# Second layer norm: centred tokens from matmuls, squares on ScalarE and one sum on VectorE, a relu on another engine, fewer unread matmuls

**Profile.** One profiled execution on the slowest core, in us unless ns is written; L12 is line 12 of the kernel. 1 busy time (PEld: TensorE's weight loads), 2 busy tenths in 40 slices (PEclk: granted clock), 3 DMA queues, 4 the chain that ended last, 5 costly groups with the idle time before them and its releaser, 6 DMA issues.

```text
span 298.9 us, 5550 instructions; the slowest of 8 cores (296.2 to 298.9 us)
## 1 busy us (share of the span) xinstructions
PE 261.9 (88%) x2115; PEld 172.2 (58%) x2115; DVE 215.5 (72%) x518; ACT 134.5 (45%) x256; POOL 69.1 (23%) x100
## 2 busy tenths in 40 slices
PE   1997969899998699996998888989999997999883
PEld 0434546655666355774676467668888654554541
DVE  2586699954988678878688966576778552579962
ACT  0048132654661425233234554447666520077882
POOL 8502000211211201221112020042222321134442
PEclk9997798999999799999799995779999999999998
DMA  6720000000000000000000000000000000000111
GB/s 164 192 54 2 0 1 0 2 0 2 1 0 0 2 0 2 2 0 0 2 0 0 2 2 1 3 0 2 4 0 2 3 2 0 0 3 23 48 39 54
DMA packets 3682, 4.62 MB, mean 15 GB/s; under 512 B 2246, under 2 KB 3303, under 8 KB 3607
## 3 DMA queue, kind: packets, MB, share of 16 engines
q1 hardware_dynamic: 3656, 4.27, 5.7%
HBM read 3.07 MB, written 1.20 MB: 14 GB/s over the span
## 4 chain that ended last, share of the span: by engine, by line
PE 48%; DVE 31%; issue 7%; ACT 5%; POOL 5%; DMA 2%; POOLq 0%; DVEq 0%; ACTq 0%
PE bank L685 11%; PE bank L597 7%; PE bank L757 6%; PE bank L786 6%; PE bank L775 5%; PE bank L664 3%; POOL trs L574 3%; DVE pl L1149 3%; DVE al L1286 2%; DVE exw L1277 2%; DMA x<-in_x 2%; DVE rx L1149 2%; DVE tst L1307 2%; PE bank L646 2%; DVE mx L1260 2%
## 5 line engine op out<-in xcount | busy, mean ns | idle before, releaser
L685 PE MATMUL bank<-qkh,wch 128*98 128x419 f16 x156 | 55.8, 358 | 0.1
L685 PE MATMUL bank<-qkl,wch 128*98 128x419 f16 x156 | 55.3, 354 | 0.0
L685 PE MATMUL bank<-qkh,wcl 128*98 128x419 f16 x156 | 55.1, 353 | 0.0
L568 POOL TENSOR_TENSOR qkl<-pl,qkh 128x465 f16<-128x465 f32 x18 | 19.5, 1084 | 107.9 <-ACT qkh L876 107.9
L1291 DVE TENSOR_TENSOR vl<-bank,vh 100x388 f16<-100x388 f32 x49 | 25.2, 558 | 11.6 <-ACT vh L876 11.4
L832 PE MATMUL bank<-w1t 96*128 96x384 bf16 x156 | 31.6, 326 | 0.0
L597 PE MATMUL bank<-x 96*128 96x512 bf16 x73 | 25.0, 498 | 6.5 <-DMA x<-in_x 6.5
L685 PEld LDWEIGHTS bank<-qkh,wch 128*98 128x98 f16 x156 | 20.2, 129 | 12.0 <-issue 3.1
L973 ACT ACTIVATE ex<-ex,sc 98x392 f32<-98x392 f32 x12 | 7.5, 623 | 40.3 <-DVE ex L1263 40.3
L685 PEld LDWEIGHTS bank<-qkh,wcl 128*98 128x98 f16 x156 | 20.2, 129 | 9.4
L685 PEld LDWEIGHTS bank<-qkl,wch 128*98 128x98 f16 x156 | 20.1, 129 | 7.7
(11 more groups left out here) (194 smaller groups left out, 539.6 us busy)
## 6 DMA issues: line engine op xcount, KB each, us to landing
out<-xo SPq DMA_DIRECT2D x7, 168.0 KB, 2.1
ah<-in_L_conv_w_dm SPq DMA_DIRECT2D x1, 600.2 KB
pl<-in_L_conv_w_dm SPq DMA_DIRECT2D x1, 600.2 KB, 13.0
x<-in_x SPq DMA_DIRECT2D x1, 504.0 KB, 5.6
x<-in_x SPq DMA_DIRECT2D x1, 336.0 KB, 6.2
x<-in_x SPq DMA_DIRECT2D x2, 168.0 KB, 7.1
ws<-in_L_ffn_W SPq DMA_DIRECT2D x2, 144.0 KB
ws<-in_L_conv_w_qkv SPq DMA_DIRECT2D x1, 108.0 KB
```

Source lines behind the costliest of these rows:

```text
L568: e.tensor_tensor(qkl[:, k, :], pl[:, k, :], qkh[:, k, :], ALU.subtract).then_inc(qk_lo, 1)
L685: last = e.matmul(conv_bank(gg), wt[:, weight(k, part), y * 2 * NO:(y + 1) * 2 * NO], rhs, start=(part == 0 and y == 0 and term == 0), sto ...
```

**Old kernel.**

| what | us |
|---|---|
| median of 3 runs (300.03 to 301.74) | 300.18 |
| the profiled execution | 300.61 |
| its span, slowest core | 298.9 |
| spans of its 8 cores | 296.2 to 298.9 |
| TensorE, VectorE, ScalarE, GpSimd busy in the span | 261.9, 215.5, 134.5, 69.1 |
| share of the chain that ended last: TensorE, VectorE, ScalarE, GpSimd, issue | 48%, 31%, 5%, 5%, 7% |

**Reference program.**

```python
x = x + conv_attention(group_norm(x))          # layer 0, (8, 96, 56, 56)
t = to_tokens(x)                               # (8, 3136, 96)
t = t + linear_attention(layer_norm(t)) @ Wff + bff
t = t + ffn(layer_norm(t))                     # the second layer norm, and the FFN behind it
x = from_tokens(t)

def layer_norm(v, eps=1e-5):                   # over the 96 channels of a token
    m = mean(v, -1); s = var(v, -1)
    return (v - m) / sqrt(s + eps)

def ffn(x):      # q_mul rounds to fp8 (5, 2), q_acc to fp16 (5, 10); W1 is 384 x 96, W2 96 x 384
    h = relu(q_acc(q_acc(q_mul(x) @ q_mul(W1).T) + q_mul(b1)))
    return q_acc(q_acc(q_mul(h) @ q_mul(W2).T) + q_mul(b2))
```

**Modification.** The tokens of the second layer norm come from four matmuls of the chunk with the matrix `cent` (1 - 1/96 on the diagonal, -1/96 elsewhere; made on GpSimd at the start) in the place of four transposes, so that what lands in PSUM has its mean taken off. ScalarE squares it, VectorE sums the squares over the channels, GpSimd scales the sum by 1/96 ahead of the eps and the power, and the normalising is one multiplication. Of the hidden parts' relus that of part 1 goes from ScalarE to VectorE. Each group of three unread matmuls of the slots becomes one of two.

```diff
@@ -102,8 +102,8 @@
         3: [("soft_max", UNITS - 1)], 4: [("soft_exp", UNITS - 1)], 6: [("probs", UNITS - 1), ("strip", 5)],
         8: [("strip", 6)]}
 
-SLOT = (("ln2_n", 1), ("warm", 3), ("attn", 0), ("hidden", 2, 0), ("warm", 3), ("ln2", 0), ("hidden", 2, 1),
-        ("hidden", 2, 2), ("warm", 3), ("ffn_out", 3), ("warm", 3), ("xq", 1), ("ffn_bias", 3))
+SLOT = (("ln2_n", 1), ("warm", 2), ("attn", 0), ("hidden", 2, 0), ("warm", 2), ("ln2", 0), ("hidden", 2, 1),
+        ("hidden", 2, 2), ("warm", 2), ("ffn_out", 3), ("warm", 2), ("xq", 1), ("ffn_bias", 3))
 
 
 def group_of_quad(q):
@@ -236,6 +236,7 @@
         wqt = sb("wqt", [C, CA])
         wf = sb("wf", [C, C])
         bfr = sb("bfr", [CA, C])
+        cent = sb("cent", [C, C])
         mask = sb("mask", [C, C])
         m_m = sb("m_m", [CA, C])
         w1t = sb("w1t", [C, FF * 128], BF16)
@@ -268,7 +269,8 @@
         tok = sb("tok", [PT, 2, 4, CA])
         thl = sb("thl", [PT, 2, 4, 2, 128], F16)
         q8 = sb("q8", [PT, 4, C], F8)
-        zn = sb("zn", [PT, 4, C])
+        zsq = sb("zsq", [PT, 4, C])
+        tss = sb("tss", [PT, 2, 4])
         h16 = sb("h16", [128, 2, CP], F16)
         h8 = sb("h8", [128, 2, FF, CP], F8)
         strip_buf = [t[:, :] for t in strips]
@@ -331,11 +333,11 @@
-        N_CONST_GN, N_CONST_QK, N_CONST, N_WIN, N_ALL = 3, 17, 23, 25, 28
+        N_CONST_GN, N_CONST_QK, N_CONST, N_WIN, N_ALL = 3, 17, 25, 27, 30
@@ -524,6 +526,9 @@
             const(e.memset(mask[:, :], float(LD) ** -0.5))
             blocks(mask, LD)
             const(e.memset(bfr[0:C, :], 0.0))
+            const(e.memset(cent[:, :], -1.0 / C))
+            const(e.affine_select(out=cent[:, :], in_=cent[:, :], compare_op=ALU.not_equal, fill=1.0 - 1.0 / C,
+                                  base=0, pattern=[[-1, C]], channel_multiplier=1))
             assert made[0] == N_CONST
 
             e.wait_ge(gn_var2, 1)
@@ -569,7 +574,11 @@
 
             def rstd(n):
                 e.wait_ge(mv_ok, n + 1)
-                e.tensor_scalar(trs[:, n % 2, :], tmv[:, n % 2, :, 1], 1e-5, None, ALU.add).then_inc(eps_ok, 1)
+                if n < NCH:
+                    e.tensor_scalar(trs[:, n % 2, :], tmv[:, n % 2, :, 1], 1e-5, None, ALU.add).then_inc(eps_ok, 1)
+                else:
+                    e.tensor_scalar(trs[:, n % 2, :], tss[:, (n - NCH) % 2, :], 1.0 / C, 1e-5, ALU.mult, ALU.add)\
+                     .then_inc(eps_ok, 1)
                 e.wait_ge(eps_ok, n + 1)
                 e.tensor_tensor(trs[:, n % 2, :], trs[:, n % 2, :], mhalf[0:PT, :], ALU.pow).then_inc(trs_ok, 1)
@@ -840,7 +849,10 @@
             def ln2(t):
                 e.wait_ge(t1_ok, t + 1)
                 e.wait_ge(xq_ok, max(t - 1, 0))
-                to_tokens(token_ps[t % 2], t).then_inc(t1_t, 1)
+                for k in range(4):
+                    last = e.matmul(token_ps[t % 2][0:PT, k * C:(k + 1) * C],
+                                    x1[:, t * CP + k * PT:t * CP + (k + 1) * PT], cent[:, :], start=True, stop=True)
+                last.then_inc(t1_t, 1)
 
             def xq_part(t):
                 e.wait_ge(q8_ok, t + 1)
@@ -1007,6 +1019,12 @@
                 e.wait_ge(gram_ok, t + 1)
                 copy(zx[0:CA, t * CP:(t + 1) * CP], tok_t_ps[0:CA, 0:CP]).then_inc(xt_t, 1)
 
+            def ln2(t):
+                e.wait_ge(t1_t, t + 1)
+                e.wait_ge(mv_ok, NCH + t)
+                e.activation(zsq[:, :, :], token_ps[t % 2][0:PT, 0:4 * C].rearrange("p (k c) -> p k c", c=C), ACT.Square)\
+                 .then_inc(zsq_ok, 1)
+
             def xq_part(t):
                 e.wait_ge(xq_t, t + 1)
                 if t >= 2:
@@ -1019,9 +1037,9 @@
                 e.wait_ge(h8_ok, max(f - 1, 0))
                 h = h16[:, f % 2, :]
                 copy(h, hid_ps[m][:, 0:CP]).then_inc(h16_ok, 1)
-                if m < FF - 1:
+                if m == 0:
                     e.wait_ge(h16_ok, f + 1)
-                    e.activation(h, h, ACT.Relu, bias=b1q[:, m:m + 1]).then_inc(h16b_ok, 1)
+                    e.activation(h, h, ACT.Relu, bias=b1q[:, 0:1]).then_inc(h16b_ok, 1)
 
             def ffn_out(t):
                 e.wait_ge(y_mm, t + 1)
@@ -1029,7 +1047,7 @@
                 copy(y16, y_ps[0:C, 0:CP]).then_inc(y16_ok, 1)
 
-                 "windows": windows, "value_sum": value_sum, "tok_split": tok_split, "gram": gram,
+                 "windows": windows, "value_sum": value_sum, "tok_split": tok_split, "gram": gram, "ln2": ln2,
                  "xq": xq_part, "hidden": hidden, "ffn_out": ffn_out})
 
         @block.vector
@@ -1352,19 +1370,16 @@
 
             def ln2(t):
                 e.wait_ge(t1_t, t + 1)
-                token_stats(NCH + t, token_ps[t % 2])
+                e.wait_ge(zsq_ok, t + 1)
+                e.tensor_reduce(tss[:, t % 2, :], zsq[:, :, :], axis=AX.X, op=ALU.add).then_inc(mv_ok, 1)
 
             def ln2_n(t):
 
                 bank = token_ps[t % 2][0:PT, 0:4 * C].rearrange("p (k c) -> p k c", c=C)
                 e.wait_ge(trs_ok, NCH + t + 1)
-                e.wait_ge(q8_ok, t)
                 n = (NCH + t) % 2
-                e.tensor_tensor(zn[:, :, :], bank, tmv[:, n, :, 0].unsqueeze(2).to_broadcast([PT, 4, C]), ALU.subtract)\
-                 .then_inc(zn_ok, 1)
-                e.wait_ge(zn_ok, t + 1)
                 e.wait_ge(xq_t, t)
-                e.tensor_tensor(q8[:, :, :], zn[:, :, :], trs[:, n, :].unsqueeze(2).to_broadcast([PT, 4, C]), ALU.mult,
+                e.tensor_tensor(q8[:, :, :], bank, trs[:, n, :].unsqueeze(2).to_broadcast([PT, 4, C]), ALU.mult,
                                 saturate=False)\
                  .then_inc(q8_ok, 1)
@@ -1373,13 +1388,12 @@
                 h = h16[:, f % 2, :]
                 if m == 0 and t >= 2:
                     e.wait_ge(y_mm, t - 1)
-                if m == FF - 1:
+                if m == 0:
+                    e.wait_ge(h16b_ok, t + 1)
+                else:
                     e.wait_ge(h16_ok, f + 1)
-                if m < FF - 1:
-                    e.wait_ge(h16b_ok, (FF - 1) * t + m + 1)
-                else:
                     e.tensor_scalar(h, h, b1q[:, m:m + 1], 0.0, ALU.add, ALU.max).then_inc(h16c_ok, 1)
-                    e.wait_ge(h16c_ok, t + 1)
+                    e.wait_ge(h16c_ok, (FF - 1) * t + m)
                 e.tensor_copy(h8[:, t % 2, m, :], h, saturate=False).then_inc(h8_ok, 1)
 
             def ffn_bias(t):
```

More of the change, by code:

```diff
@@ L322, in build @@
          gs_ok chain_mm chain_ok
-         attn_mm t1_ok t1_t zn_ok q8_ok xq_t xq_ok
+         attn_mm t1_ok t1_t zsq_ok q8_ok xq_t xq_ok
          hid_mm h16_ok h16b_ok h16c_ok h8_ok y_mm y16_ok y16b_ok o_ok out_ok0 out_ok1"""
@@ L333, in build @@
          gs_ok, chain_mm, chain_ok,
-         attn_mm, t1_ok, t1_t, zn_ok, q8_ok, xq_t, xq_ok,
+         attn_mm, t1_ok, t1_t, zsq_ok, q8_ok, xq_t, xq_ok,
          hid_mm, h16_ok, h16b_ok, h16c_ok, h8_ok, y_mm, y16_ok, y16b_ok, o_ok, out_ok0, out_ok1) = \
```

**After the run.** Faster: a run takes 1.6% less time than it did.

The changed kernel took 296.06 us (median of 4 runs, 294.62 to 296.44) against 300.56 us for the kernel before beside it (300.03 to 301.74). The ratio is 0.9839, with a 95% interval of 0.981 to 0.9868: 4.5 us or 1.6% faster. The profiled execution took 294.62 us, its slowest core 292.8 us.

What follows compares the result with a forecast made beforehand. The last 45 us were bound by the VectorE and GpSimd chain, TensorE nearly as full. Gains of 1.0 twice, 0.5, four times 0.2 and 0.6 made 3.9 us, discounted to 3.4: 296.8 us, range 293.6 to 300.2.

Steps and rivals of the forecast that it cites:

- The path: Last 45 us: waits run through VectorE and GpSimd, TensorE nearly as full; the chain gets 1.1 us less a chunk.
- The light slots: First two slots, more than half of TensorE's 4.20 us unread matmuls, follow the chain: 1.0 us gained each, the third 0.5.
- The full slots: Four full slots, held by TensorE and ScalarE, gain 0.2 us each; TensorE gives back only some 0.3 us a slot.
- The price of the turns: On TensorE the four turns, about 0.5 us today, were estimated double as true f32 products: 0.5 us more a slot.
- Stays even: ScalarE loses one relu of 0.67 us and gains a square put at no more than that.
- The drain: At the end, one normalising pass and a relu shorten the last chunk: 0.6 us gained.
- The discount: The summed gain of 3.9 us was cut to 3.4, since new waits on the square will eat some.
- the slower side: Granted clock falls to half level for a slot or two while f32 products are dearer: about 303 us; over 1% slower 0.08.
- the new constants: Two constants made on GpSimd at the start, expected to cost nothing.

**Why the prediction was right, and where its sum was not.**

**The main cause.** The last stage runs from the first residual addition (`attn` on VectorE) to the end. Its full slots are those in which every step has a chunk; in the light ones at its start the steps that lag behind have none yet. Before, each full slot was a loop of VectorE and GpSimd of 4.82 us (normalise, residual, cast, statistics, power); after, it is TensorE's queue of 4.16 us. TensorE's queue before stood at about 4.4 us, and ScalarE waited 0.57 us a slot for VectorE. The new norm by itself, with its dearer turns and its square, lifts TensorE's queue to 4.82 us and the loop through ScalarE to 5.00. Only the three parts together lower all three limits, and with any one left out most of the gain is gone:

| parts of the change present | kernel, us | ratio to before | stage, us |
|---|---|---|---|
| none | 300.56, 300.39, 300.46 | 1 | 45.67 |
| two unread matmuls | 300.57 | 1.0012 | 45.50 |
| relu moved, two unread matmuls | 300.91 | 1.0015 | 45.91 |
| norm | 301.82 | 1.0044 | 47.34 |
| norm, two unread matmuls | 299.92 | 0.9992 | 45.22 |
| norm, relu moved | 298.82 | 0.9961 | 44.50 |
| all three | 296.06 | 0.9839 | 40.96 |

With the old norm put back the gain is gone, with the relu put back 3.9 us of it, with the unread matmuls put back 2.8 us (3.5 in the stage). These sum to far over 4.5 us, which is what limits that stand side by side look like. The moved relu by itself was not measured.

**The path, right.** The prediction said that the stage follows the chain of VectorE and GpSimd, that it gets about 1.1 us a chunk shorter, and that TensorE and ScalarE then hold the full slots. The chain of waits before shows the loop, and the changed kernel has the sum at 0.55 us and one pass for two. The second light slot still follows that chain after the change and is 1.28 us shorter; a sum of squares made twice (0.55 us more) costs 0.46 us there and nothing in the last full slot, where TensorE's pieces fill the 4.16 us. It forecast 296.8 us in 293.6 to 300.2 and faster by over 1% as likeliest; measured were 296.06 us.

**The light slots, right in sum by errors that cancel.** It gave the first two slots 1.0 us each and the third 0.5. The distances between residual additions fell by 0.40, 1.28 and 0.91 us, 2.6 for 2.5. The first gave least because its path holds pieces that the prediction did not put on the chain: in the trace after, it goes from unread matmuls at 253.53 us to the turn with `cent` (0.77 us for 0.34), the square (0.49), the sum and the power. One unread matmul more costs 0.16 us there, and a second sum 0.46. In the next slot turn and square run beside other work, and nothing of them is paid.

**The full slots, the step that was mis-sized.** The prediction took TensorE as nearly full before, busy 4.63 of 4.90 us, with 0.3 us a slot to be had, and gave a full slot 0.2 us. Two full slots, measured between additions, gained 1.01 and 0.66 us. (The slot itself was 4.82 us; the stretch of 4.90 reached a little beyond it.) The busy time counts matmuls whose modelled ends overlap the next one. In the chain of waits each piece has the time it really holds the queue: an unread matmul 0.16 us and not the 0.20 of the busy sum, attention 0.75, hidden 0.57, output 0.57, turn back 0.20, transposes 0.34. With twelve unread ones that is about 1.96 + 0.75 + 0.57 + 0.57 + 0.20 + 0.34 = 4.4 us, an estimate for the old slot of 4.82: TensorE had 0.4 us of room before the change took anything off it. The kernel with three unread matmuls again bears it out, with slots of 4.81 us, 0.43 of which are the dearer turns. Before, the turn in the chain, and the wait in a full slot:

```profile
255.37 0.34 PE bank L792 x4
```

```profile
275.53 0.74 PE L857 MATMUL bank<-strip,w1t 96*128 96x448 fp8e5 x3 [0.27 <-ACT strip L1014]
```

The Trainium skill, Perfetto Trace Analysis, Identifying the Most-Contended Engine, warns of this figure: the busy share of matmuls is not a good measure of how close TensorE is to its roofline, since the instructions are pipelined. The trace agrees that it misleads: 4.63 us busy and about 4.4 held, by the estimate above.

**The price of the turns, right.** It estimated double for f32 products, 0.5 us more a slot. Four transposes hold TensorE 0.34 us and four products 0.77, 0.43 more. The busy time of the four transposes, 0.5 us, was again more than they held. The Trainium skill, FP8 and Floating Point Precision, TensorE Precision Notes, has true FP32 make four passes through the array. The trace agrees: the attention product, f32 with 448 columns, takes 0.75 us at the 2.4 GHz level, which is 1,800 cycles or four a column.

**ScalarE, right in its sum and wrong in its weight.** "Stays even" held: the square costs 0.49 us for a relu of 0.67. But the prediction gave the moved relu no part in the sum. With it put back the kernel took 299.92 us, because ScalarE, busy 3.81 of 4.90 us before, is in a loop with TensorE (fp8 copy, hidden products, unread matmuls, turn, square, copies and relu), and with the square and that relu in it the loop is 4.84 us.

**The drain, too high.** It gave 0.6 us to the drain, the work on the last chunk, and 0.2 to each of the two full slots behind the last addition, 1.0 in all. From the last addition to the end fell by 0.45 us in all.

**The discount and the slower side.** The discount from 3.9 to 3.4 us for new waits was not called for: the stage got 4.71 us shorter. So the forecast of 296.8 us for 296.06 is nearer than its terms were: the full slots were put too low and the drain too high. The clock did not fall; it is 1.00 in the slots shown, and its mean over the stage is 0.98 after and 0.97 before. That the new constants cost nothing at the start is not shown: GpSimd makes them from 11.86 to 12.44 us, where on the slowest core it still waits 1.27 us for VectorE afterwards, but on three of the eight cores no wait is left behind them.

**What to carry to other kernels.**

Before a loop is shortened, write down the next two: for each engine the time that its own pieces hold it in one period, from the chain of waits and not from the busy sum, and for an engine in a loop the round through its neighbours. If they stand within some tenths of a microsecond, a change that shifts work from the first to the others can gain nothing alone (here 0.4% slower), and must come with relief for them. And an edit that was measured as worthless, as taking out unread matmuls was here, is worth measuring again once the limit has moved: nothing in the kernel before, 2.8 us in the changed one.

**What the runs showed of the hardware.**

Two things that were not expected, both between VectorE and GpSimd. First, the old second normalising pass, the same instruction on the same shape, took 0.56 us in the early slots and 0.80 us from the slot on in which GpSimd adds the output. Timelines of VectorE and of GpSimd before (start us, length us):

```profile
267.77 0.56 DVE L1367 TENSOR_TENSOR q<-zn,trs 112x384 fp8e5<-112x384 f32 x1
...
272.34 0.80 DVE L1367 TENSOR_TENSOR q<-zn,trs 112x384 fp8e5<-112x384 f32 x1
```

```profile
271.69 1.03 POOL L586 TENSOR_TENSOR xo<-x,strip 96x448 f32<-96x448 f32 x1
```

It began 0.38 us before GpSimd's addition ended at 272.72 and ended 0.42 us after it. With the old norm put back and the other two parts left, it began 0.44 us before that end, took 0.86 us and ended again 0.42 us after it. The 0.24 us are on the loop: the slots went from 4.57 to 4.82 us at that point. The pass of the changed kernel reads PSUM in place of `zn`, and stayed at 0.56 us in all seven slots, over the same additions. Second, the other way round: GpSimd's power on 112 x 4 took 1.04 us before and 1.25 us in the full slots after, and 1.21 us with the old norm and the moved relu, when VectorE ran casts and relus on f16 in SBUF beside it. Such work beside it is not enough by itself: with the relu back on ScalarE a cast and a relu ran inside the power too, and it took 1.01 us. There it began 0.15 us before the cast; where it took 1.14 us or more, it began in the middle of one, with 0.24 to 0.30 us of the cast to go. What decides it was not tested. The changed kernel hides it under TensorE's queue.

The Trainium skill, SBUF — State Buffer, SBUF: two separate sides, has one shared port pair that a VectorE operation with two SBUF inputs, or in a 2-port mode, takes against GpSimd, the later one blocking wholly. The trace agrees for the first case: the pass that starts during the addition finishes only behind it, by 0.42 us in both kernels, and with one input in PSUM it isn't held up. It does not start afresh there, as 0.42 us is less than its 0.56. No run here took the addition away, so that its cost is read from the traces alone.
